# Linear attention of a two-layer kernel: numerators in column tiles, queries double-buffered, denominators spread by DMA

**Profile.** One profiled execution on the slowest core, in us unless ns is written; L12 is line 12 of the kernel. 1 busy time (PEld: TensorE's weight loads), 2 busy tenths in 40 slices (PEclk: granted clock), 3 DMA queues, 4 the chain that ended last, 5 costly groups with the idle time before them and its releaser, 6 DMA issues.

```text
span 1598.0 us, 25811 instructions
## 1 busy us (share of the span) xinstructions
PE 1491.2 (93%) x8816; PEld 1165.8 (73%) x8816; DVE 977.9 (61%) x2358; ACT 599.9 (38%) x1115; POOL 393.3 (25%) x385
## 2 busy tenths in 40 slices
PE   8999899998899999997999989888999999889997
PEld 5666576766577777775978787868787878657775
DVE  4666666666755555555667565747575757475553
ACT  2111110114444444445343434343434343344443
POOL 2211111122455555551000000000000000145654
PEclk9999999999999999999999999999999999899999
DMA  7000000000000000001000000000000000000000
GB/s 270 1 1 1 1 0 0 1 1 0 1 1 1 1 0 0 1 1 45 1 1 1 1 2 1 2 2 1 1 2 1 1 1 1 1 1 14 14 14 14
DMA packets 3938, 16.10 MB, mean 10 GB/s; under 512 B 1544, under 2 KB 1552, under 8 KB 3088
## 3 DMA queue, kind: packets, MB, share of 16 engines
q1 hardware_dynamic: 3824, 14.63, 2.5%
HBM read 12.53 MB, written 2.10 MB: 9 GB/s over the span
## 4 chain that ended last, share of the span: by engine, by line
PE 75%; DVE 14%; issue 6%; ACT 3%; POOL 1%; DVEq 0%; DMA 0%; POOLq 0%; ACTq 0%; SPq 0%
PE bank L454 10%; PE bank L456 10%; PE bank L455 10%; PE bank L517 6%; PE bank L641 5%; PE bank L497 5%; PE bank L649 4%; PE bank L706 4%; PE bank L638 4%; PE bank L567 3%; PE bank L676 2%; PE bank L622 2%; PE bank L656 2%; PE bank L670 2%; PE bank L715 1%
## 5 line engine op out<-in xcount | busy, mean ns | idle before, releaser
L1014 DVE TENSOR_TENSOR ft<-fs,bank 128x512 f32<-128x512 f32 x192 | 132.0, 688 | 182.8 <-PE bank L456 175.7
L1259 POOL TENSOR_TENSOR h_lo<-y_or_h,h_hi 128x512 fp32r<-128x512 f32 x144 | 185.8, 1293 | 198.9 <-ACT h_hi L766 198.9
L840 ACT ACTIVATE fs<-bank 128x512 f32<-128x512 f32 x208 | 124.5, 598 | 261.7 <-PE bank L456 261.7
L454 PE MATMUL bank<-x_hi,w_hi 128*128 128x512 f32 x480 | 209.6, 437 | 7.1 <-issue 3.0
L456 PE MATMUL bank<-x_hi,w_lo 128*128 128x512 f32 x480 | 191.7, 399 | 0.0
L455 PE MATMUL bank<-x_lo,w_hi 128*128 128x512 f32 x480 | 190.7, 397 | 0.0
L641 PE MATMUL bank<-v,probs 128*128 128x65 f32 x1024 | 142.3, 262 | 0.0
L1326 POOL TENSOR_TENSOR rstd<-var,minus_half 128x4 f32<-128x4 f32 x32 | 32.5, 1017 | 427.1 <-DVE var L1221 427.1
L641 PEld LDWEIGHTS bank<-v,probs 128*128 128x128 f32 x1024 | 134.7, 192 | 0.0
L850 ACT ACTIVATE fs<-bank 128x512 f32<-128x512 f32 x128 | 78.7, 615 | 143.5 <-PE bank L456 142.9
L517 PE MATMUL bank<-probs,arena 128*128 128x128 f32 x1024 | 123.5, 276 | 0.7 <-DVE probs L960 0.7
(11 more groups left out here) (157 smaller groups left out, 2881.8 us busy)
## 6 DMA issues: line engine op xcount, KB each, us to landing
w_ffn<-in_w SPq DMA_DIRECT2D x1, 3264.0 KB, 22.4
XT<-in_x SPq DMA_DIRECT2D x1, 2048.0 KB, 11.0
out<-XT SPq DMA_DIRECT2D x8, 256.0 KB, 2.0
w_ffn<-in_w SPq DMA_DIRECT2D x1, 1728.0 KB, 7.1
w<-in_w SPq DMA_DIRECT2D x1, 1536.0 KB, 7.8
w<-in_sel SPq DMA_DIRECT2D x1, 1152.0 KB, 15.6
cst<-in_cst SPq DMA_DIRECT2D x1, 1024.0 KB, 6.6
w2o<-in_w2o SPq DMA_DIRECT2D x1, 512.0 KB, 7.7
```

Source lines behind the costliest of these rows:

```text
L454: pe.matmul(out_, w, x, start=start, stop=False)
L840: act.activation(fs[:, s % 2, :], bank[s % 2][:, :], ACT.Silu).then_inc(f_s[i], 1)
L1014: dve.tensor_tensor(dst, fs[:, s % 2, :], bank[2 + s % 2][:, :], ALU.mult).then_inc(f_t[i], 1)
L1259: pool.tensor_tensor(h_lo[:, s % 3, :], fh[s % 3], h_hi[:, s % 3, :].bitcast(F32), ALU.subtract).then_inc(f_hl[i], 1)
```

**Old kernel.**

| what | value |
|---|---|
| time, median of 3 runs | 1597.8 us (1596.86 to 1599.91) |
| time of the profiled execution | 1599.8 us |
| span of the profiled execution | 1598.0 us |
| TensorE matmul busy | 1491.2 us (93%) |
| VectorE busy | 977.9 us (61%) |
| ScalarE busy | 599.9 us (38%) |
| GpSimd busy | 393.3 us (25%) |
| mean granted TensorE clock | 0.976 |
| chain that ended last | PE 75%, DVE 14%, issue 6%, ACT 3%, POOL 1% |

**Reference program.**

```python
def _L1_attn_ref(x, Wq, Wk, Wv, Wo):
    H, HD = (16, 64)
    EPS = 1e-06
    def _feature_map(x):
        return jax.nn.elu(x) + 1.0
    def _causal_linear_attention(q, k, v, eps=EPS):
        def step(carry, qkv_t):
            S, z = carry
            q_t, k_t, v_t = qkv_t
            S = S + jnp.einsum('bhd,bhe->bhde', k_t, v_t)
            z = z + k_t
            num = jnp.einsum('bhd,bhde->bhe', q_t, S)
            den = jnp.einsum('bhd,bhd->bh', q_t, z) + eps
            return ((S, z), num / den[..., None])
        ...
    q = _feature_map(proj(Wq))
    k = _feature_map(proj(Wk))
    v = proj(Wv)
    y = _causal_linear_attention(q, k, v)
    y = y.transpose(0, 2, 1, 3).reshape(b, t, H * HD)
    return y @ Wo

x = _layernorm(x + _L0_attn_ref(x, ...), axis=-1)
x = _layernorm(x + _L0_ffn_ref(x, ...), axis=-1)
x = _layernorm(x + _L1_attn_ref(x, ...), axis=-1)
x = _layernorm(x + _L1_ffn_ref(x, ...), axis=-1)
```

**Patch.**

- The numerators come out feature-major: the state and the values are the stationary operands, the queries and the scores the moving ones. The state's part uses 64x64 quarters of the array, the scores' part 128x64 halves; the transposes of y go.
- The denominators have products of their own (four strips of 32 columns, 4 of them used), since the value tile now has four columns of zeros and a one after its 64 features. VectorE takes the reciprocal, one DMA stores it in memory, and two DMAs read it back spread over 64 partitions each. GpSimd then divides.
- The update makes only the diagonal 64x64 blocks, in two column halves, and VectorE adds it to the state straight from the bank.
- Queries have two sets of buffers, and the list of a group holds the queries, and the first keys, values and scores, of the next group; scores are made a chunk ahead. A first and a last list fill and drain this.
- ScalarE copies the transposed keys (VectorE before) and the numerators.

```diff
-PARTS = {"q": 1, "kv": 4, "kT": 2, "sc": 4, "num": 3, "U": 3, "yT": 2}
+PARTS = {"kv": 4, "kT": 2, "sc": 4, "num": 4, "den": 1, "U": 2}
+VW = D2 + 4
-def units2():
-    order = [("q", p) for p in range(PAIRS)] + [("kv", 0), ("kv", 1), ("kT", 0)]
-    for c in range(NC):
-        order.append(("sc", c))
-        order.append(("U", c))
-        if c:
-            order.append(("yT", c - 1))
-        if c + 1 < NC:
-            order.append(("kT", c + 1))
-        order.append(("num", c))
-        if c + 2 < NC:
-            order.append(("kv", c + 2))
-    order.append(("yT", NC - 1))
+FIRST2 = [("q", p, 0) for p in range(PAIRS)] + parts("kv", 0) + parts("kv", 1, 0, 1) + parts("kT", 0)
+FIRST2 += parts("kv", 1, 2, 3) + parts("sc", 0) + parts("kT", 1)
+def loop2():
+    nexts = [("q", p, 0) for p in range(PAIRS)]
+    order = []
     for c in range(NC):
+        order += parts("num", c, 0, 1) + nexts[3 * c:3 * c + 1] + parts("sc", c + 1) + nexts[3 * c + 1:3 * c + 2]
+        order += parts("num", c, 2, 3) + parts("den", c) + parts("U", c)
+        order += parts("kv", c + 2, 0, 1) + nexts[3 * c + 2:3 * c + 3] + parts("kv", c + 2, 2, 3) + parts("kT", c + 2)
+    return order
+LAST2 = [u for u in LOOP2 if u[0] != "q" and u[1] < NC]
...
@@ TAIL of stage 2
-    (("wo0", 1.5), ("wo1", 6), ("wo2", 2), ("wo3", 2.5), ("r", 0), ("mean", 2), ("c", 2), ("sq", 0),
+    (("y", 7), ("wo0", 4), ("wo1", 2), ("wo2", 2), ("wo3", 2), ("r", 2), ("mean", 2), ("c", 2),
...
@@ buffers
-        v2 = sb("v2", [P, 2, H2, D2 + 1])
+        v2 = sb("v2", [P, 2, H2, VW])
-        S2 = sb("S2", [P, PAIRS, 2 * (D2 + 1)])
+        S2 = sb("S2", [P, PAIRS, VW])
+        den2 = sb("den2", [P, CH])
+        rden = sb("rden", [P, 2, CH])
+        yn = arena3[:, 0:2048].rearrange("p (b q h t) -> p b q h t", b=2, q=4, h=2)
+        rb = arena3[:, 2048:4096].rearrange("p (b q h t) -> p b q h t", b=2, q=4, h=2)
+        den_rows = nc.dram_tensor("den_rows", (2, 4, 16, 2, CH), F32)
...
@@ SyncE
+            def spread_denominators(g, c):
+                n, turn = g * NC + c, g * 2 + c // 2
+                wait_apart(sp, c_den, 2 * n + 2, passed_sp)
+                wait(sp, d_rb[c % 2], 32 * turn)
+                sp.dma_start(den_rows[c % 2].rearrange("q r h t -> (q r h) t"), rden[:, c % 2, :])\
+                  .then_inc(d_den[c % 2], 16)
+                wait_apart(sp, d_den[c % 2], 16 * (turn + 1), passed_sp)
+                wait(sp, c_yT, n - 1)
+                for i in range(2):
+                    src = den_rows[c % 2, :, i:i + 1, :, :].rearrange("q i h t -> i q h t")
+                    sp.dma_start(rb[64 * i:64 * i + 64, c % 2, :, :, :], src.to_broadcast([64, 4, 2, CH]))\
+                      .then_inc(d_rb[c % 2], 16)
...
@@ TensorE
-                        for p in range(p0, p1):
-                            o_ = (p - p0) * 2 * W
-                            pe.matmul(bank[4 + m][:, o_:o_ + 2 * W], q2[:, p, c * CH:(c + 1) * CH],
-                                      S2[:, p, :], start=True, stop=False)
-                            for h in range(2):
-                                last = pe.matmul(bank[4 + m][:, o_ + h * W:o_ + (h + 1) * W],
-                                                 probs[:, c % 2, 2 * p + h, :], v2[:, c % 2, 2 * p + h, :],
-                                                 start=False, stop=(h == 1))
+                elif step == "num":
+                    if m == 0:
+                        wait(pe, c_yn, 2 * n)
+                        wait(pe, c_add, 2 * n)
+                        pe.sem_inc(passed_pe, 1)
+                    o_ = slice(m * CH, (m + 1) * CH)
+                    for i in range(2):
+                        for h in range(2):
+                            rows = slice(64 * h, 64 * h + 64)
+                            pe.matmul(bank[4 + h][64 * i:64 * i + 64, o_], S2[rows, 2 * m + i, 0:D2],
+                                      q2[mine][2 * m + i][rows, t0], start=True, stop=False)
+                    if m == 0:
+                        pe.wait_ge(c_v, g * 8 + (2 * c + 2))
+                    if m % 2 == 0:
+                        pe.wait_ge(c_mask, n * 4 + (m + 2))
+                    for h in range(2):
+                        for i in range(2):
+                            head = 2 * (2 * m + i) + h
+                            last = pe.matmul(bank[4 + h][64 * i:64 * i + 64, o_], v2[:, c % 2, head, 0:D2],
+                                             probs[:, c % 2, head, :], start=False, stop=True)
+                elif step == "den":
+                    for i in range(2):
+                        for q in range(4):
+                            pe.matmul(b[32 * q:32 * q + 4, 0:CH], S2[:, 2 * q + i, D2:VW], q2[mine][2 * q + i][:, t0],
+                                      start=(i == 0), stop=False)
+                        for h in range(2):
+                            for q in range(4):
+                                head = 2 * (2 * q + i) + h
+                                last = pe.matmul(b[32 * q:32 * q + 4, 0:CH], v2[:, c % 2, head, D2:VW],
+                                                 probs[:, c % 2, head, :], start=False, stop=(i == 1 and h == 1))
                     elif step == "U":
-                        for p in range(p0, p1):
-                            o_ = (p - p0) * 2 * W
-                            last = pe.matmul(b[:, o_:o_ + 2 * W], k2[:, c % 2, p * P:(p + 1) * P],
-                                             v2[:, c % 2, 2 * p:2 * p + 2, :], start=True, stop=True)
+                    for t in range(4):
+                        for h in range(2):
+                            head = 2 * (4 * m + t) + h
+                            last = pe.matmul(b[64 * h:64 * h + 64, t * VW:(t + 1) * VW],
+                                             k2[:, c % 2, head * D2:(head + 1) * D2], v2[:, c % 2, head, :],
+                                             start=True, stop=True)
-                    elif step == "yT":
-                        pe.wait_ge(c_y, n + 1)
-                        for t in range(4):
-                            q_ = 4 * m + t
-                            last = pe.transpose(b[:, t * P:(t + 1) * P], y2[:, 2 * q_:2 * q_ + 2, :], ident)
...
@@ ScalarE
+                if step == "num" and m == 3:
+                    act.wait_ge(c_num, n + 1)
+                    wait(act, c_yT, n - 1)
+                    for h in range(2):
+                        act.activation(yn[:, c % 2, :, h, :], bank[4 + h][:, :].rearrange("p (q t) -> p q t", q=4),
+                                       ACT.Copy).then_inc(c_yn, 1)
...
+                else:
+                    act.activation(kT2[:, 4 * m:4 * m + 4, :], b[:, :].rearrange("p (q t) -> p q t", q=4),
+                                   ACT.Copy).then_inc(c_kT, 1)
...
@@ VectorE
+                elif step == "den":
+                    dve.tensor_scalar(den2[:, :], b[:, 0:CH], 1e-6, None, ALU.add).then_inc(c_den, 1)
+                    wait(dve, d_den[c % 2], 16 * (g * 2 + c // 2))
+                    dve.wait_ge(c_den, 2 * n + 1)
+                    dve.reciprocal(rden[:, c % 2, :], den2[:, :]).then_inc(c_den, 1)
+                else:
+                    own = S2[:, 4 * m:4 * m + 4, :]
+                    if par == 1 and c == NC - 1:
+                        dve.memset(own, 0.0).then_inc(c_add, 1)
+                    else:
+                        dve.tensor_tensor(own, own, b[:, 0:4 * VW].rearrange("p (q w) -> p q w", q=4),
+                                          ALU.add).then_inc(c_add, 1)
...
@@ GpSimd
+            def divide(g, c):
+                n = g * NC + c
+                wait_apart(pool, c_yn, 2 * n + 2, passed_pool)
+                wait_apart(pool, d_rb[c % 2], 32 * (g * 2 + c // 2 + 1), passed_pool)
+                if c == 0:
+                    wait_apart(pool, c_y_out, g, passed_pool)
+                pool.tensor_tensor(yT2[:, :, c * CH:(c + 1) * CH],
+                                   yn[:, c % 2, :, :, :].rearrange("p q h t -> p (q h) t"),
+                                   rb[:, c % 2, :, :, :].rearrange("p q h t -> p (q h) t"), ALU.mult).then_inc(c_yT, 1)
...
+                    if step == "num" and c and m == 2:
+                        divide(g, c - 1)
```

More of the change, by code:

```diff
@@ new lines @@
+LOOP2 = loop2()
+LAST2 = [u for u in LOOP2 if u[0] != "q" and u[1] < NC]
+LISTS2 = {"first": FIRST2, "loop": LOOP2, "last": LAST2}
+RING_JOBS = {k: [u for u in units if u[0] != "num"] for k, units in LISTS2.items()}
+PLACE = {k: {u: j for j, u in enumerate(jobs)} for k, jobs in RING_JOBS.items()}
+FEATURE = {k: {u: j for j, u in enumerate(u for u in units if u[0] == "q" or u[0] == "kv" and u[2] < 2)}
+           for k, units in LISTS2.items()}
+assert all(len(jobs) % RING == 0 for jobs in RING_JOBS.values())
@@ new lines, with job_at, feature_at, list_of @@
+UNITS2 = LOOP2
+def job_at(kind, g, unit):
+    j = PLACE[kind][unit]
```

(167 more changed lines are left out.)

277 lines of the change are left out of this document (72 added, 205 removed), and 3 rows, old and new, of the table TAIL.

**Estimate beforehand.** The prediction took TensorE to bound the linear-attention stage, busy 593.17 of 640 us. From 1597.8 us it took 35 us for shorter TensorE work and 40 us for less waiting: about 1523 us, range 1460 to 1590.

**After the run.** The edit cost 0.85% of the run time.

| | before | after |
|---|---|---|
| time, median of 5 runs | 1596.96 us (1594.33 to 1599.91) | 1612.3 us (1604.28 to 1613.31) |
| ratio after to before | | 1.0085 (95% interval 1.0061 to 1.0109) |
| span of the profiled execution | 1598.0 us | 1602.5 us |
| mean granted TensorE clock | 0.976 | 0.963 |
| TensorE matmul busy | 1491.2 us | 1473.1 us |

The profiled execution of after (1604.28 us) is the quickest of its five, so its trace shows about 8 us less than the median.

A forecast was written before the change was run, and what follows sets the result against it.

The forecast's parts named there:

- The new tiles overlap, and TensorE saves 35 us: Linear-attention stage: small tiles running side by side cut TensorE's work by 1.1 us a chunk, 35 us in 32 chunks.
- four-wide estimate: Four quadrants or four column strips on TensorE overlap twice as well as two halves, at 0.032 us a record.
- The second gain is waiting, net 40 us: Linear-attention stage: TensorE's 46.8 us of idle time mostly goes, with slow work after waits; net of new waits, 40 us.
- Against that stand new waits of key transposes, and the pipeline's ends: Costs set against the waiting gain: key transposes wait on the features, and the pipeline has ends; no separate size.
- The copies just change engines: Copies move from one engine to another; no time was added or taken off for them.
- VectorE loses work: VectorE has less to do after the change; no size given.
- The denominators' trips have most of a chunk to land: The denominators' trips through memory have most of a chunk's time to finish; no cost was counted.
- The slow clock goes with the waits: TensorE's slow-clock work after waits goes along with the idle time; counted within the net 40 us.
- The strongest way to end slower, tiles one after another, 1813 us: Column tiles do not overlap: 16.5 us a chunk against 8.3 us, about 1813 us; any slower result had chance 0.19.

**Why the prediction was wrong.**

**Main cause.** The change shortened TensorE's work and gave the gain back as waits and as slower products, above all because its list of units sets a query product directly behind the scores. All products but the numerators take turns on four PSUM banks, the ring. The scores fill all four, and the query product needs the first of them, so TensorE stands until VectorE has masked the scores in it, with numerators that need no ring bank queued behind. With the list alone reordered, so that the numerators stand between the scores and the queries, the same work took 1567.96 us instead of 1612.3 us (0.9815 of the kernel before instead of 1.0085), and TensorE's waits for the masks fell from 33.2 to 4.5 us.

**Second cause.** GpSimd's divide stops VectorE operations that read two SBUF operands, and so makes the masks later. With the divide cut to 8 of 128 tokens (the rest left out), and nothing reordered, the kernel took 1584.48 us, and the waits for the masks fell from 33.2 to 18.5 us; with the reordered list and the cut divide, 1549.35 us. The two causes overlap: the reordering also moves the divide away from the combines of the queries.

**Where TensorE's time went.** The stage from its first query product to the last of the replaced products, in us, from one start to the next (profiled executions; the changed kernel's is about 8 us quicker than its median):

| | before | changed | reordered | reordered, divide cut |
|---|---|---|---|---|
| replaced products | 271.5 | 220.8 | 209.5 | 205.9 |
| all other products | 320.2 | 351.7 | 345.8 | 339.6 |
| idle | 51.3 | 66.8 | 49.3 | 40.6 |
| sum | 643.0 | 639.3 | 604.6 | 586.1 |
| mean granted clock | 0.97 | 0.95 | 0.97 | 0.98 |

Behind these sums the changed kernel waits another 10.6 us, until the last chunk is divided. The change saved 51 us on the products that it replaced, but the others took 31 us longer and idle time grew by 26 us, together more than was saved. The reordering gave back 17.5 us of idle time and as much of faster products.

**Step by step.**

- *The new tiles overlap, and TensorE saves 35 us.* Right in its mechanism, too small in its size: the replaced products took 51 us less. The prediction took 7.2 us a chunk in place of 8.3 us; rows of the trace give 6.35 us in place of 8.2 us. Its four-wide estimate (0.032 us a record) held for the denominators (0.030 us); quarters cost more (0.046 us), halves 0.074 us where it took 0.064 us, and the update's halves less (0.034 us, with 68 columns). By the Trainium skill ("TensorEngine Tiling (Array Packing)", Theoretical Speedup), a small dimension of at most 64 gives up to 2 times, of at most 32 up to 4 times: the strips' 0.030 us against 0.129 us at full height, 4.3 times, agree roughly.
- *The second gain is waiting, net 40 us.* This is the step that failed. Idle time of TensorE in the stage grew, from 46.8 to 75.8 us in the same 640 us. That scores are made a chunk ahead helps what reads the masks, the numerators; it does nothing for what needs the bank back. The wait for the masks had been a wait for the bank before, too: it stood in front of the state update, which reads keys and values and no scores (28.7 us before, 33.2 us after). The prediction looked at the consumer of the data and not at the next unit in the ring.
- *Against that stand new waits of key transposes, and the pipeline's ends.* Named rightly, without a size of their own: 7.3 us for the transposes (before, the scores waited 3.8 us for the copied keys), and 10.6 us at the end of the stage, where the last denominators go through memory and the divide.
- *The copies just change engines.* In the changed kernel the copies of the transposed keys, now on ScalarE, cost no wait; with the list reordered the scores waited 9.5 us for them.
- *VectorE loses work.* True, 76 us of it in the stage's windows, and TensorE's waits for its masks grew all the same: in the wait of 4.70 us, a routing step and a combine stood ahead of the masks, and the divide held one of the routing's operations. That GpSimd's new work could lengthen VectorE's was missed altogether.
- *The denominators' trips have most of a chunk to land.* It held but for the last chunk: a trip's second part took 5.5 us in the median and cost TensorE 0.3 us elsewhere.
- *The slow clock goes with the waits.* It did the reverse with more waits: behind a wait of 4.70 us the granted clock was 0.50 (1.2 GHz), and over the whole run its mean fell from 0.976 to 0.963. With the list reordered it was 0.973. The sum also took all other products to cost what they did before, or less; they took 31 us more.
- *The strongest way to end slower, tiles one after another, 1813 us.* It did not happen; the way that did was not among those weighed.

Even with 0.5 us of waits for masks and with a cut divide the kernel stayed 26 us above the forecast 1523 us. Of the 40 us that should have come from waiting, the stage's idle time gave 11 us there (51.3 to 40.6 us). Waits for key copies (9.4 us) and state additions (8.1 us) are the longest that are left in it, and the wait at the end of the stage (8.4 us) comes on top; their worth was not measured singly. The other products still took 19 us more than before, at a granted clock no lower than before; changes between full-size and small tiles, some 0.1 us each, are part of that, and the rest is open. That the order costs most and the divide comes second is shown by the runs; how much of the divide's 19 us in the reordered kernel comes through which VectorE operation is open, as only 4 us of it are waits for masks.

**What to carry to other kernels.**

When units share a ring of buffers, the wait is set by the next unit that takes a bank, not by the one that reads the result: behind a burst that fills the ring, put work that needs no bank, as long as the engine that empties the ring is late. Before counting on an idle engine for new work, look at what it shares with the engine on which the critical one waits, and at which operations will lie beside it. A saving in busy time is only worth what the waits leave of it, and a wait like the one of 4.70 us here costs slow products besides.

**What the runs showed of the hardware.**

- A GpSimd product of 128x1024 elements with two SBUF operands (2.37 us) held up VectorE operations with two SBUF operands that met it: a combine of 0.692 us took up to 2.716 us (mean 1.353 us for one of the query tiles), a comparison of 0.226 us took 1.94 us and ended with the divide. Of the masks, with a bank and one SBUF operand, 36 lay beside a divide, and none of all took over 0.693 us; with a short divide the combines of that tile took 0.692 us again. This agrees with the Trainium skill ("SBUF — State Buffer", Who interferes with whom): a VectorE instruction with two SBUF inputs contends with a GpSimd instruction that reads SBUF, and one with at most one SBUF input, outside the two-port modes, does not. One operation with constants and a single SBUF operand of 128x16 took 2.22 us beside a divide, 0.17 us otherwise; in which mode it ran no trace shows.
- Float32 matmuls in tiles of 64x64, 128x64 and 128x32, in groups of different tiles, took 0.046, 0.074 and 0.030 us a record of 128 columns, against 0.064 us with two row halves and 0.129 us (130 columns) at full height.
- The last pass of a full-size product of 512 columns took 0.32 us from its start to the next one's when small tiles followed it, and 0.23 us when another full-size product did.
- A reciprocal of 128x128 elements on VectorE took 0.953 us, where one of 128x6 took 0.191 us.
